# A Flamingo block on eight cores: first context read by rows, one loop turn without an expert piece, two routing steps moved

### What does this kernel compute?

```python
x = x + tanh(g_xattn) * xattn(ctx, layernorm(x), Wq, Wkv, Wo)    # 16 heads of 64
x = x + tanh(g_ffn)   * ffn(layernorm(x), gate_w, eg, eu, ed, sg, su, sd)

# xattn: ctx [16, 375, 256] and the latents [16, 112, 256], both layernormed,
# give keys and values (375 + 112 rows); the latents give the queries
logits = q k^T / sqrt(64);  w = softmax(logits);  out = (w v) @ Wo
# ffn: one shared expert and the best 2 of 4 experts, inner width 688
scores = softmax(x @ gate_w.T);  topk_w, topk_idx = top_k(scores, 2)
y = sum_e comb_e * (silu(x eg_e) * (x eu_e)) @ ed_e
y = y + (silu(x sg) * (x su)) @ sd
```

### Which lines change?

The first batch's context goes out in three transfers, one for each of the three rows that a partition holds, each with its own semaphore, and the statistics of a row wait for its own transfer (and for the small one of the last 5 partitions); the first batch's aggregation of a row is put behind the statistics of the next. The warm-up before the first transposes is 14 products instead of 17. Turn 1 of the first loop has no expert piece; turns 2 to 7 hold the same ten pieces (0, 1, 1, 2, 2, 2, 2 in turns 1 to 7, where it was 1, 1, 1, 2, 2, 2, 1). ScalarE writes the high part of the second batch's tokens ahead of a piece of expert 0. VectorE does routing steps 0 and 1 right after `multiply_rows(1)`, the other ten where they were.

```diff
-WARM = (17, 3)
+WARM = (14, 3)
...
-        EARLY = [[], [(1, 0)], [(1, 1)], [(1, 2)], [(1, 3), (1, 4)], [(1, 5), (0, 0)],
-                 [(0, 1), (0, 2)], [(0, 3)]]
+        EARLY = [[], [], [(1, 0)], [(1, 1)], [(1, 2), (1, 3)], [(1, 4), (1, 5)],
+                 [(0, 0), (0, 1)], [(0, 2), (0, 3)]]
...
-            load_ctx(0, 0, SR - ODD)
+            for r in range(CT):
+                sp.dma_start(ctx_raw[0:SR - ODD, 0, r, :],
+                             ctx_in[0, 0:CT * (SR - ODD), :].rearrange("(p r) d -> p r d", r=CT)
+                             [:, r, :]).then_inc(ctx_row[r], 16)
...
             silu_rows(0)
+            tokens_hi(1)
             early_expert_hi(0, IN_LOOP)
-            tokens_hi(1)
...
             def context_stats(b, r):
-                dve.wait_ge(ctx_loaded[b], 32)
+                if b == 0:
+                    dve.wait_ge(ctx_row[r], 16)
+                    dve.wait_ge(ctx_loaded[0], 16)
+                else:
+                    dve.wait_ge(ctx_loaded[1], 32)
...
             for r in range(CT):
                 context_stats(0, r)
-            context_var(0)
+                if r > 0:
+                    context_var(0, r - 1)
+            context_var(0, CT - 1)
             context_eps(0)
...
             multiply_rows(0)
             multiply_rows(1)
+            for i in range(2):
+                route_step(i)
             token_units_lo(0)
...
                 if n == MT:
                     units_lo(n - 1)
-                    for i in range(ROUTED):
+                    for i in range(2, ROUTED):
                         route_step(i)
```

More of the change, by code:

```diff
@@ L235, in flamingo_block @@
         ctx_loaded = [sem(f"ctx_loaded{b}") for b in range(B)]
+        ctx_row = [sem(f"ctx_row{r}") for r in range(CT)]
         wk_in = [sem(f"wk_in{i}") for i in range(KPARTS)]
@@ L1027, in context_stats, with context_var @@
             def context_stats(b, r):
-                dve.wait_ge(ctx_loaded[b], 32)
-                dve.bn_stats(st[:, b, r, :], ctx_raw[:, b, r, :]).then_inc(c_stats, 1)
[L1031 to L1035, removed]
+                if b == 0:
[3 more added lines that the diff above has]
+                    dve.wait_ge(ctx_loaded[1], 32)
+                dve.bn_stats(st[:, b, r, :], ctx_raw[:, b, r, :]).then_inc(c_stats, 1)
+            def context_var(b, r):
+                dve.wait_ge(c_stats, CT * b + r + 1)
+                dve.bn_aggr(mv[:, b, r, :], st[:, b, r, :]).then_inc(c_aggr, 1)
             def context_eps(b):
-                dve.wait_ge(c_aggr, b + 1)
+                dve.wait_ge(c_aggr, CT * (b + 1))
                 dve.tensor_scalar(ve[:, b, 0:CT], mv[:, b, 0:CT, 1], EPS, None, ALU.add
@@ L1167, in _ @@
                 context_stats(1, r)
-            context_var(1)
+            for r in range(CT):
+                context_var(1, r)
             context_eps(1)
```

### What did one profiled run look like?

One profiled execution on the slowest core, in us unless ns is written; L12 is line 12 of the kernel. 1 busy time (PEld: TensorE's weight loads), 2 busy tenths in 40 slices (PEclk: granted clock), 3 DMA queues, 4 the chain that ended last, 5 costly groups with the idle time before them and its releaser, 6 DMA issues.

```text
span 176.2 us, 3537 instructions; the slowest of 8 cores (175.2 to 176.2 us)
## 1 busy us (share of the span) xinstructions
PE 168.3 (95%) x1320; PEld 142.8 (81%) x1320; DVE 106.9 (61%) x260; ACT 107.0 (61%) x233; POOL 73.7 (42%) x90
## 2 busy tenths in 40 slices
PE   6899999999999999999999899999979999999983
PEld 6768879967776777788677679769979999999982
DVE  0689753433756564345574773536599898985552
ACT  3174587465996597874565482646856876733440
POOL 2387857711899969996073341153300000000000
PEclk9999999999999999999999999999999999999999
DMA  4998430076001940000000000199996000000001
GB/s 122 222 275 327 111 136 0 0 222 280 6 2 48 292 166 4 0 0 0 4 0 0 0 6 0 44 280 308 285 326 272 0 4 0 0 4 0 2 2 52
DMA packets 3699, 16.74 MB, mean 95 GB/s; under 512 B 552, under 2 KB 1000, under 8 KB 2914
## 3 DMA queue, kind: packets, MB, share of 16 engines
q1 hardware_dynamic: 3672, 16.50, 29.9%
q10 hardware_dynamic: 10, 0.02, 0.1%
HBM read 16.29 MB, written 0.23 MB: 94 GB/s over the span
## 4 chain that ended last, share of the span: by engine, by line
PE 74%; ACT 7%; DVE 5%; POOL 5%; issue 4%; DMA 3%; POOLq 1%; DVEq 0%
PE bank L418 15%; PE bank L420 14%; PE bank L419 14%; PE bank L554 6%; PE bank L597 6%; PE bank L571 6%; PE bank L470 3%; PE bank L479 3%; PE bank L462 3%; DMA ctx_raw<-in_ctx 3%; POOL w_l L1441 2%; ACT prob L851 1%; POOL wo_l L1384 1%; ACT w_h L879 1%; PE bank L433 1%
## 5 line engine op out<-in xcount | busy, mean ns | idle before, releaser
L1095 DVE TENSOR_REDUCE nmax<-bank 112x1 f32<-112x487 f32 x32 | 19.8, 659 | 21.1 <-PE bank L554 21.1
L1404 POOL TENSOR_SCALAR prob<-prob,rinv 112x487 f32<-112x487 f32 x32 | 21.6, 686 | 24.3 <-DVE rinv L1102 24.3
L851 ACT ACTIVATE prob<-bank,nmax 112x487 f32<-112x487 f32 x32 | 21.0, 662 | 11.7 <-DVE nmax L1095 11.6
L419 PE MATMUL bank<-xnT_h,w_l 128*128 128x224 f32 (+1 forms) x94 | 25.7, 273 | 0.0
L418 PE MATMUL bank<-xnT_h,w_h 128*128 128x224 f32 (+1 forms) x94 | 25.7, 273 | 0.0
L420 PE MATMUL bank<-xnT_l,w_h 128*128 128x224 f32 (+1 forms) x94 | 25.7, 273 | 0.0
L1441 POOL TENSOR_TENSOR w_l<-raw,w_h 128x360 fp32r<-128x360 f32 x24 | 22.4, 958 | 5.4 <-ACT w_h L879 5.3
L989 ACT ACTIVATE sl<-bank 128x224 f32<-128x224 f32 (+1 forms) x26 | 9.2, 356 | 18.0 <-PE bank L420 17.8
L420 PEld LDWEIGHTS bank<-xnT_l,w_h 128*128 128x128 f32 (+1 forms) x94 | 17.9, 190 | 0.0
L419 PEld LDWEIGHTS bank<-xnT_h,w_l 128*128 128x128 f32 (+1 forms) x94 | 17.8, 189 | 0.0
L418 PEld LDWEIGHTS bank<-xnT_h,w_h 128*128 128x128 f32 (+1 forms) x94 | 17.8, 189 | 0.0
(11 more groups left out here) (142 smaller groups left out, 413.4 us busy)
## 6 DMA issues: line engine op xcount, KB each, us to landing
raw<-in_experts SPq DMA_DIRECT2D x5, 1392.0 KB, 8.9
raw<-in_experts SPq DMA_DIRECT2D x5, 768.0 KB, 10.8
wq<-in_wq SPq DMA_DIRECT2D x1, 1024.0 KB, 10.3
raw<-in_wv SPq DMA_DIRECT2D x2, 512.0 KB, 11.0
raw<-in_wo SPq DMA_DIRECT2D x2, 512.0 KB, 5.6
raw<-in_wk SPq DMA_DIRECT2D x3, 256.0 KB, 6.7
ctx_raw<-in_ctx SPq DMA_DIRECT2D x2, 360.0 KB
raw<-in_wk_first SPq DMA_DIRECT2D x1, 288.0 KB, 4.6
```

What stands on the lines that cost most here:

```text
L419: pe.matmul(out_ap, s_lo, m_hi, start=False, stop=False)
L851: act.activation(prob[:, n % 4, 0:SK], score_banks(b, j)[u][0:L, 0:SK], ACT.Exp, bias=nmax[:, n:n + 1], accum_out=rsum[:, n:n + 1]).then_i ...
L1095: dve.tensor_reduce(nmax[:, n:n + 1], score_banks(b, j)[u][0:L, 0:SK], AX.X, ALU.max, negate=True).then_inc(maxed, 1)
L1404: pool.tensor_scalar(prob[:, n % 4, 0:SK], prob[:, n % 4, 0:SK], rinv[:, n:n + 1], 1.0, ALU.mult, ALU.mult).then_inc(normed, 1)
```

### How long did it take before?

| | before |
|---|---|
| median of 3 runs | 178.17 us (178.08 to 178.29) |
| the profiled execution | 178.03 us |
| its span, slowest core (all cores) | 176.2 us (175.2 to 176.2) |
| granted TensorE clock, mean of a core | 0.999 to 1.000 |
| PE busy (matmuls) | 168.3 us, 95% |
| DVE / ACT / POOL busy | 106.9 / 107.0 / 73.7 us |
| DMA, share of 16 engines' span on the main queue | 29.9% |

### Did it help?

Faster: a run takes 1.2% less time than it did.

The change made the kernel faster: 176.00 us (median of 4 runs, 175.83 to 176.25) against 178.12 us for the kernel before on the same chip (4 runs, 177.87 to 178.29). The ratio is 0.9883, with a 95% interval of 0.9864 to 0.9901. The profiled execution has a span of 174.0 us on its slowest core (173.0 to 174.0 over the cores), where it was 176.2. In all comparisons runs disturbed by a lowered clock of a die are left out (one of them, of 198.37 us, with the single transfer); two of the experiments had no others, and only the landing of their transfers is read.

The account below looks back on a forecast made before the run. The prediction took TensorE, busy 95% of the span, to bound the kernel. Its gains of 0.5 (start), 0.6 (loop), 1.3 (last stage) and 0.1 (tokens' high part) summed to 2.5 us, giving 175.7 us, range 175.0 to 176.8.

Parts of the forecast that it names:

- The last stage: End of the kernel: with routing steps 0 and 1 done earlier, both TensorE gaps for hidden units close, 1.3 us gained.
- The loop: First loop, turn 1: without its expert piece GpSimd's scaling is not late and TensorE's next keys come sooner, 0.6 us gained.
- The start: First context load: by rows, two of three statistics and aggregations run while the last row is coming, 0.5 us gained.
- The high part of the second batch's tokens ahead of an expert piece: Second batch's tokens: writing their high part first gives 0.1 us.
- The rival: Key projections: fewer warm-up products, longer pause, granted clock falls for some 5 us; 179.0 us, chance 0.03 for slower.

### Why was the prediction right in sum, and which step failed?

The forecast was 175.7 us (175.0 to 176.8), 2.5 us faster; measured were 176.0 us, 2.1 us faster, and a ratio of 0.9883. Direction and range held. Of the four terms of the sum one was right, two were mis-sized and one brought nothing where a gain was forecast. That the sum came so close is in part luck: the last stage gave some 0.4 us more than forecast, which made up for half of the 0.8 us that were missing at the start. The main cause of the gain is the move of routing's first two steps: with that move alone the kernel took 176.46 us against 177.97 (ratio 0.9909), 1.6 of the 2.1 us.

- **The last stage: forecast 1.3 us, measured 1.6 to 1.75.** The mechanism was right. VectorE runs its list in order, and in the middle of routing it stood 1.84 us for an exponential on GpSimd that it had asked for only just before. Asked for 4 us earlier, the answer is there when VectorE comes to need it, and routing ends at 125.10 instead of 127.79. The gaps of 0.95 and 0.46 us in TensorE closed, as forecast; they are 1.41 us, of which the forecast counted 1.3 without a reason. What it left out came on top: the product behind each wait was followed by the next only after 0.21 us, where it is 0.12 without a wait, and a small gap ahead of unit 7's product (0.07 us) and 0.10 us up to the end went as well. That no other limit stood close behind shows in the trace: TensorE is busy 12.00 of 12.00 us from 118 to 130, where it was 11.21.
- **The loop: forecast 0.6 us, measured 0.5 to 0.6.** In turn 1 GpSimd split an expert piece ahead of the output weights and began scaling late. Without that piece TensorE's transposes take 0.98 instead of 1.26 us and the next keys start 0.61 us sooner; the change of the turns alone gave 0.5 us (ratio 0.9972, 0.9962 to 0.9982). The piece went to the last turn, where GpSimd was idle.
- **The start: forecast 0.5 us gained, measured no gain (0.27 us lost on the slowest core, 0.0 at the median of the eight).** This step failed. The forecast said that two of three statistics and their aggregations can run while the last row is on its way, which they do but for the second aggregation (0.66 us saved), and that the later issue and smaller packets would eat only 0.2 us of it. They ate 0.9: the last row lands at 5.8 us (median of the eight cores) where the whole context had landed at 4.9. With a single transfer and all else as after, the kernel took 175.66 us against 176.00; the two intervals overlap, so the loss is not proven by the times, but the gain of 0.5 is excluded. The cause lies in how a transfer by rows is made up: packets of 1 KB, skipping in the source, in place of 3 KB in one piece (which of the two counts was not tried apart). Between 2 and 4 us the DMA engines are as busy (0.85 against 0.88) and move 143 GB/s instead of 232. Three transfers issued at the same distances but by partitions (45, 45 and 30, packets of 3 KB) landed at 4.9 us, so the later issue of the last one costs nothing to be seen. The forecast put the shorter warm-up at nothing. On three of eight cores of the kernel before the 17 products had themselves held the transposes back, by an estimated 0.2 to 0.7 us, and this is why the median core lost nothing while the slowest did.
- **The high part of the second batch's tokens ahead of an expert piece: forecast 0.1 us, measured 0.03.** ScalarE began it at 114.58 before, 0.48 us after the transposes' start at 114.10, and now begins it at 114.20, 0.45 us after 113.75. It was hardly held up by the piece ahead of it.
- **The rival: the clock falls because fewer warm-up products leave a longer pause, 179.0 us.** It did not come true as a time, but what it rests on exists, in a smaller size. In the kernel with three transfers of 40 partitions one core was at 1.2 GHz from 9 to 12 us, not for 5 us, after a pause of 1.94 us, and the runs with such a core were 0.5 to 1.3 us slower. In the kernel after, one of four runs had a core with a mean clock of 0.990 (176.25 us, the slowest of the four); in 14 runs of the kernel before no core was below 0.997, nor in the 11 runs with the routing or the turns alone, all with 17 products. With 14 products and the single transfer none of three runs had such a core, too few to tell whether the 14 products or the later landing are to blame.

The Trainium skill, "DMA: Bandwidth & Descriptors", section "Why small descriptors are slow (HBM only)", gives a fixed cost of about 3 cycles for each packet beside its 32-byte beats. For 1 KB (32 beats) against 3 KB that is an estimate of some 6% by its figures. The trace agrees in direction and shows a far larger size: 36% less moved for the same busy share in that stretch (143 GB/s at 0.85 against 232 at 0.88), in traffic of which the transfers by rows are a part and in which they also skip in the source. Here the measurement decides.

### What carries over to other kernels?

When an engine that works through a fixed list waits for a short answer from another engine, ask for the answer some steps earlier: two instructions of 0.17 us, moved ahead by 4 us, gave three quarters of the gain here, at no cost. Before cutting a load into parts so that work can start on the first one, ask what the cut does to the packets: what counts is when the last part lands. Three parts cut across partitions kept packets of 3 KB and landed at 4.9 us, three cut within each partition's row had 1 KB and landed at 5.8. When gaps behind a late engine are counted, go on counting until that engine has caught up.

### What did the runs show of the hardware?

- At the same busy share, the DMA engines moved 143 GB/s with much of the traffic in packets of 1 KB and 232 GB/s with most of it in packets of 2 to 3 KB (medians of eight cores, 2 to 4 us).
- With two transfers of 2 KB each in packets of 16 bytes ahead of it, and its own issue 0.9 us later, the context landed at 7.0 us instead of 4.7 (medians).
- A transfer of 120 KB in 120 packets landed 2.2 us after its issue, and the third of its kind 4.6 us after its own, on the slowest core.
- A pause of TensorE of 1.9 us was followed by a fall to 1.2 GHz on one core and not on another (core 7 of the same execution, 1.97 us), nor on a core that paused 2.24 us with the single transfer.
